# Drains behind TensorE's products carry its signals in the gather stage, and the routing is reordered

**Profiler page.** How to read it: one execution, slowest core, us unless ns; L and a number is a source line. 1 busy time by engine, 2 the same in 40 slices (tenths; PEclk the granted TensorE clock), 3 DMA queues, 4 the chain that set the end, 5 groups by cost and what they waited for, 6 DMA issues and landing times.

```text
span 515.9 us, 7313 instructions
## 1 busy us (share of the span) xinstructions
PE 397.9 (77%) x1927; PEld 269.7 (52%) x1928; DVE 312.3 (61%) x831; ACT 214.9 (42%) x415; POOL 207.1 (40%) x235
## 2 busy tenths in 40 slices
PE   8999999994998987720154740969997777899984
PEld 7888888883998974510022310434443333344453
DVE  3698888888488997740063210567754444577794
ACT  3334455552333666620131310537654343566420
POOL 2011111113200999677336775630056566620420
PEclk9999999997898995765565865799998798999998
DMA  7207443222208440852131121100092111100029
GB/s 180 61 1 185 122 116 94 76 68 79 77 4 246 114 126 1 300 183 54 31 95 46 51 51 41 43 20 2 0 333 77 36 46 46 45 21 1 1 65 250
DMA packets 53020, 43.68 MB, mean 85 GB/s; under 512 B 20686, under 2 KB 45980, under 8 KB 52732
## 3 DMA queue, kind: packets, MB, share of 16 engines
q1 hardware_dynamic: 44276, 32.09, 21.5%
q0 software_dynamic: 4416, 9.05, 6.6%
q10 hardware_dynamic: 4296, 2.15, 1.5%
HBM read 34.86 MB, written 8.42 MB: 84 GB/s over the span
## 4 chain that ended last, share of the span: by engine, by line
PE 35%; issue 28%; another core or an unknown queue 14%; DVE 10%; ACT 6%; DVEq 3%; POOL 2%; POOLq 0%; ACTq 0%
PE P L914 15%; PE P L848 5%; ACT P L1229 3%; DVE BIG L1643 3%; PE P L679 2%; PE P L886 2%; DVE H L1759 2%; POOL rs L547 2%; PE P L763 2%; PE P L1023 1%; PE P L671 1%; PE P L654 1%; PE P L688 1%; DVEq L1637 1%
## 5 line engine op out<-in xcount | busy, mean ns | idle before, releaser
L1643 DVE TENSOR_TENSOR BIG<-BIG,P 128x512 f32 x138 | 94.9, 687 | 102.3 <-ACT P L1229 58.1
L914 PE MATMUL P<-w1T,arena 128*128 x276 | 143.6, 655 | 14.1 <-DVE BIG L1643 9.4
L914 PEld LDWEIGHTS P<-w1T,arena 128*128 128x128 f32 x276 | 52.3, 208 | 70.4 <-issue 69.8
L1229 ACT ACTIVATE P<-P 128x512 f32<-128x512 f32 x138 | 72.6, 580 | 1.2 <-PE P L914 1.2
L594 POOL DMA_INDIRECT XN<-table,arena x60 | 58.6, 977 | 36.1 <-issue 17.4
L1220 ACT COPY arena<-P 128x384 f32<-128x384 f32 (+1 forms) x48 | 22.3, 465 | 107.0 <-remote 59.6
L594 POOL DMA_INDIRECT arena<-table,arena x42 | 39.7, 946 | 56.9 <-PE P L914 39.8
L547 POOL TENSOR_TENSOR rs<-ve,mhalf 123x4 f32<-123x4 f32 x16 | 17.9, 1118 | 107.2 <-DVE ve L1303 107.2
L1064 ACT ACTIVATE arena<-P 128x492 f32<-128x492 f32 x48 | 27.9, 583 | 50.3 <-PE P L636 50.3
L594 POOL DMA_INDIRECT BIG<-table,arena x36 | 35.6, 989 | 22.9 <-remote 11.0
L636 PE MATMUL P<-xh,wh 128*128 128x498 f32 x144 | 42.3, 402 | 0.0
(11 more groups left out here) (239 smaller groups left out, 630.6 us busy)
## 6 DMA issues: line engine op xcount, KB each, us to landing
arena<-kpad SPq DMA_DIRECT2D x16, 492.0 KB, 4.1
XN<-in_L_ffn_w SPq DMA_DIRECT2D x1, 4096.0 KB
arena<-in_x SPq DMA_DIRECT2D x16, 224.0 KB
table<-XN SPq DMA_DIRECT2D x4, 896.0 KB
BIG<-table SPq DMA_DIRECT2D x1, 2048.0 KB
out<-H SPq DMA_DIRECT2D x8, 224.0 KB
out<-H ACTq DMA_DIRECT2D x8, 224.0 KB
BIG<-table SPq DMA_DIRECT2D x1, 1024.0 KB
```

The source lines that it names most:

```text
L914: mm = nc.tensor.matmul(bank[:, :], stat, w1T[:, bass.ds(e * FF, FF)], start=True, stop=True)
L1229: nc.scalar.activation(bank[:, :], bank[:, :], ACT.Silu).then_inc(silu_done, 1)
L1643: v.tensor_tensor(at, at, bank[:, :], ALU.add).then_inc(esum_step, 1)
```

**Starting point.**

| | before |
|---|---|
| time, median of 3 | 522.41 us (521.59 to 522.43) |
| the profiled execution: its own time | 517.68 us |
| its span | 515.9 us |
| mean granted TensorE clock | 0.864 |
| busy PE / DVE / ACT / POOL | 397.9 / 312.3 / 214.9 / 207.1 us |
| chain that ended last | PE 35%, issue 28%, another core or an unknown queue 14%, DVE 10%, ACT 6% |

**Task.**

```python
h = _L0_tok_ref(x, kernel)                 # gated convolution of window 3, scan over time: 64 x 123 x 128
h = h + gelu(long_convolution(_layernorm(h)))
h = h + _L0_ffn_ref(_layernorm(h), gate_weight, w1, w2)

def _L0_ffn_ref(hidden_states, gate_weight, w1, w2):
    x = hidden_states.reshape(-1, D)                          # 7872 x 128
    gate_logits = x @ gate_weight.T
    top_vals, top_idx = jax.lax.top_k(gate_logits, 2)
    routing_w = jax.nn.softmax(top_vals, axis=-1)
    mask = jnp.any(top_idx[:, :, None] == jnp.arange(E)[None, None, :], axis=1)
    h = silu(einsum('td,efd->tef', x, w1))
    counts = jnp.sum(mask, axis=0)
    h_sum = jnp.einsum('tef,te->ef', h, mask)                 # sum over an expert's tokens
    h_mean = h_sum / max(counts, 1)
    y_mean = einsum('ef,edf->ed', h_mean, w2)
    return einsum('tk,tkd->td', routing_w, y_mean[top_idx])
```

**Modification.**

- Matmuls whose signals are raised while rows are gathered lose their `then_inc`; a `drain` of TensorE behind the matmul raises the semaphore instead. This holds for all signals of quarters 2 and 3 of the routing (`past`) and for `group_mm` of every expert group. Transposes of w1, `tile_experts` and group 0's transposes keep the signal on the instruction.
- Quarter 3's norms are all done by ScalarE (16, before 8 on ScalarE and 8 on GpSimd).
- The routing is reordered: the counts of earlier quarters are added to a rank's bank ahead (`counts_behind`), and the transposes of w1 are placed 0-1, 2-7, 8-9, 10-11, 12-15 where they were 0-3, 4-6, 7-15. The codes of the first list come ahead of its experts, and `codes` no longer waits for `eid_ready`.
- SyncE stores quarter 2 and quarter 3 to the table between the clears of `esum`, before behind all of them.
- The last six tiles get signals of their own (`last_transposed`, `last_mm`).

```diff
-NORM_POOL = 8
+NORM_POOL = (8, 8, 8, 0)
...
-        for part, q in ((range(0, 4), 0), (range(4, 7), 1), (range(7, E), 2), ((), 3)):
+        for part, q in ((range(0, 2), 0), ((), 1), (range(2, 10), 2), (range(10, 12), 3)):
...
             clear(7, 8, 16)
+            write_table(2)
             clear(11, 0, 4)
+            write_table(3)
             clear(13, 4, 6)
             clear(15, 6, 8)
-            for g in range(QA, NQ):
-                write_table(g)
...
+            def past(mm, done, routing_half):
+                if routing_half == 0:
+                    mm.then_inc(done, 1)
+                else:
+                    pe.drain().then_inc(done, 1)
...
+            def counts_behind(q, lo, hi):
+                if lo == 0:
+                    pe.wait_ge(count_ready, q)
+                    if q >= 2:
+                        pe.wait_ge(rank_read, q)
+                        pe.wait_ge(bitsT_ready, q)
+                for c in range(lo, hi):
+                    nc.tensor.matmul(PK[q][0:T, :], spread(c, T), samef[:].unsqueeze(1).to_broadcast([128, 4, 128]),
+                                     start=(c == 0), stop=False)
...
-                mm.then_inc(pick_mm, 1)
+                past(mm, pick_mm, q // QA)
...
-                    if q < QA:
-                        mm.then_inc(ring_mm, 1)
-                    elif a % 2 == 1:
-                        mm.then_inc(ring_mm, 2)
+                    past(mm, ring_mm, q // QA)
+                    if q == 2 and a >= 1:
+                        counts_behind(3, 2 * (a - 1), 2 * a)
...
             def codes(nth, bank, HBs, chunks, before):
-                pe.wait_ge(eid_ready, nth)
...
-                mm.then_inc(code_mm, 1)
+                past(mm, code_mm, nth - 1)
...
-                if opens:
-
-                    mm.then_inc(group_mm, 1)
+                if signal is group_mm:
+
+                    pe.drain().then_inc(group_mm, 1)
+                elif signal is not None:
+                    mm.then_inc(signal, 1)
...
-            for m in range(7, 10):
+            codes(1, P[4], HBA, 2 * QA, 0)
+            counts_behind(2, 0, 4)
+            tile_experts(1, NA)
+            for m in range(2, 8):
                 w1_transposes(m)
-            codes(1, P[4], HBA, 2 * QA, 0)
-            load_experts(0, 0)
-            for m in range(10, E):
+
+
+            ranks(2)
+            for m in range(8, 10):
                 w1_transposes(m)
-
-
-            ranks(2)
             bit_transposes(2)
             matches(2)
             picks(2)
             pick_transposes(2)
+            for m in range(10, 12):
+                w1_transposes(m)
             ranks(3)
```

More of the change, by code:

```diff
@@ L43 @@
 QW = QB * E
-NORM_POOL = 8
+NORM_POOL = (8, 8, 8, 0)
+NORM_ACT = [list(range(q * QB, (q + 1) * QB - NORM_POOL[q])) for q in range(NQ)]
 NCHUNK = 2 * NQ
@@ L79 @@
 EARLY_GROUPS = UNROLLED // GG
+TRIPLES = (NT - REGS) // GG
+assert (NT - REGS) % GG == 0
 SPLIT = 112
@@ L294, in build @@
         XP = (P[0], P[1], P[2], P[3], P[6], P[7])
-        total_at, base_at, count_at, eid_at = P[2][:, 400:401], P[2][:, 402:403], P[2][:, 384:384 + E], P[2][0:1, 408:408 + NB]
+        total_at, base_at, count_at = P[2][:, 400:401], P[2][:, 402:403], P[2][:, 384:384 + E]
+        eid_at = (P[0][0:1, 408:408 + NA], P[2][0:1, 408:408 + NB])
         W1_AT, MATCH_AT = {}, {}
         at_ring = 2 * NHB
-        for part, q in ((range(0, 4), 0), (range(4, 7), 1), (range(7, E), 2), ((), 3)):
+        for part, q in ((range(0, 2), 0), ((), 1), (range(2, 10), 2), (range(10, 12), 3)):
             for m in part:
@@ L304, in build @@
                 MATCH_AT[q, a], at_ring = at_ring, at_ring + 1
+        for m in range(12, E):
+            W1_AT[m], at_ring = at_ring, at_ring + 1
         const_in = sem("const_in")
@@ L385, in build @@
         group_mm = sem("group_mm")
+        last_transposed = sem("last_transposed")
+        last_mm = sem("last_mm")
         GT_ready = sem("GT_ready")
@@ L491, in write_table @@
                 sp.wait_ge(xn2_act, g + 1)
-                sp.wait_ge(xn2_pool, g + 1)
+                if NORM_POOL[g]:
+                    sp.wait_ge(xn2_pool, g + 1)
                 for lo, hi in ((0, SPLIT), (SPLIT, T)):
@@ L576, in norms @@
                 pool.wait_ge(rstd2, g + 1)
-                for b in range((g + 1) * QB - NORM_POOL, (g + 1) * QB):
+                for b in range((g + 1) * QB - NORM_POOL[g], (g + 1) * QB):
                     a = nc.gpsimd.tensor_scalar(XN[0:T, b], H[0:T, b], mm2[0:T, 0, b:b + 1],
                                                 rs2[0:T, b:b + 1], ALU.subtract, ALU.mult)
-                a.then_inc(xn2_pool, 1)
+                    if b == (g + 1) * QB - 1:
+                        a.then_inc(xn2_pool, 1)
             norms(0)
@@ L710, in ranks @@
                                           start=True, stop=True)
[L711 to L714, removed]
+                past(mm, count_mm, q // QA)
                 nc.tensor.matmul(bank[0:T, :], trib[0:T, 0:T], mask[0:T, q].unsqueeze(1).to_broadcast([T, 2, QW]),
[L716 to L719, removed]
+                                 start=(q == 0), stop=False)
                 pe.wait_ge(count_ready, q + 1)
@@ L725, in ranks @@
                                  samef[:].unsqueeze(1).to_broadcast([128, 2, 128]), start=False, stop=False)
-                nc.tensor.matmul(bank[0:T, :], identb[0:T, 0:T], OH[0:T, q].rearrange("p k b e -> p (k b e)"),
-                                 start=False, stop=True).then_inc(rank_mm, 1)
+                mm = nc.tensor.matmul(bank[0:T, :], identb[0:T, 0:T], OH[0:T, q].rearrange("p k b e -> p (k b e)"),
+                                      start=False, stop=True)
+                past(mm, rank_mm, q // QA)
                 base = P[q][:, 4:6]
@@ L733, in ranks @@
                 nc.tensor.matmul(P[q][:, 5:6], samef[:], cntP[:, 2 * q:2 * q + 1], start=False, stop=False)
-                nc.tensor.matmul(base, befb[:], cntP[:, 2 * q:2 * q + 2], start=False, stop=True).then_inc(base_mm, 1)
+                mm = nc.tensor.matmul(base, befb[:], cntP[:, 2 * q:2 * q + 2], start=False, stop=True)
+                past(mm, base_mm, q // QA)
             def picks(q):
@@ L753, in bit_transposes @@
                     pe.wait_ge(bitsT_ready, q)
-                nc.tensor.transpose(PK[q][:, 0:T], bits_f[0:T], ident[0:T, 0:T]).then_inc(bits_mm, 1)
+                mm = nc.tensor.transpose(PK[q][:, 0:T], bits_f[0:T], ident[0:T, 0:T])
+                past(mm, bits_mm, q // QA)
             def matches(q):
@@ L762, in matches @@
                     part = slice(a * OG * BITS, (a + 1) * OG * BITS)
-                    mm = nc.tensor.matmul(PR[at % 2][0:T, :], bitsT[part, :], matchb[part, :],
-                                          start=True, stop=True)
-                    if q < QA:
-                        mm.then_inc(ring_mm, 1)
-                    elif a % 2 == 1:
-                        mm.then_inc(ring_mm, 2)
+                    mm = nc.tensor.matmul(PR[at % 2][0:T, :], bitsT[part, :], matchb[part, :], start=True, stop=True)
+                    past(mm, ring_mm, q // QA)
+                    if q == 2 and a >= 1:
+                        counts_behind(3, 2 * (a - 1), 2 * a)
             def pick_transposes(q):
@@ L773, in pick_transposes @@
                     mm = nc.tensor.transpose(P[q][:, h * 128:(h + 1) * 128], Vs[:, h * 128:(h + 1) * 128], ident[:])
-                mm.then_inc(VT_mm, 1)
+                past(mm, VT_mm, q // QA)
             pe.wait_ge(pool_const, 1)
@@ L859, in totals @@
                     mm = nc.tensor.matmul(total_at, samef[:], cntP[:, c:c + 1], start=(c == 0), stop=(c == chunks - 1))
-                mm.then_inc(total_mm, 1)
+                past(mm, total_mm, nth - 1)
             def tile_base(nth):
                 pe.wait_ge(tiles_ready, nth)
-                nc.tensor.matmul(base_at, befe[:], tilesb[:, nth - 1:nth], start=True, stop=True).then_inc(tile_base_mm, 1)
+                mm = nc.tensor.matmul(base_at, befe[:], tilesb[:, nth - 1:nth], start=True, stop=True)
+                past(mm, tile_base_mm, nth - 1)
             def tile_experts(nth, n):
                 pe.wait_ge(ends_ready, nth)
-                nc.tensor.matmul(eid_at[:, 0:n], onef[0:E - 1, 0:1], ends[:, 0:n], start=True, stop=True).then_inc(eid_mm, 1)
+                nc.tensor.matmul(eid_at[nth - 1], onef[0:E - 1, 0:1], ends[:, 0:n], start=True, stop=True).then_inc(eid_mm, 1)
             def codes(nth, bank, HBs, chunks, before):
-                pe.wait_ge(eid_ready, nth)
                 for c in range(chunks):
@@ L888, in g_transposes @@
                     mm.then_inc(group_mm, 1)
+                elif isinstance(g, int) and g > TRIPLES:
+                    mm.then_inc(last_transposed, 1)
             def transposes_of(g):
@@ L903, in load_experts, with expert @@
                 pe.load(words[parity], eid[0:1, bass.ds(block, 1)])
```

(114 more changed lines are left out.)

**Outcome.** The edit cost 2.5% of the run time.

| | before | after |
|---|---|---|
| time, median of 10 runs | 522.23 us (518.14 to 524.79) | 535.10 us (532.88 to 541.72) |
| ratio to before, 95% interval | | 1.0254 (1.0217 to 1.0292) |
| the profiled execution: time, span | 517.68, 515.9 us | 536.56, 534.8 us |
| mean granted TensorE clock | 0.864 | 0.878 |
| busy PE / DVE / ACT / POOL | 397.9 / 312.3 / 214.9 / 207.1 us | 404.7 / 312.1 / 218.6 / 201.9 us |

What follows compares the result with a forecast made beforehand. From 214 to 481 us late matmul signals, not arithmetic or gathers, bound the kernel: 36.7, 31.1, 5.0 and some 20 more, about 90 us. Taking back 50 gives 522 - 50 = 472 us, 8 in 10 between 438 and 520.

Steps and rivals of the forecast that it cites:

- The drain's signal gets through where the matmul's does not: From 214 to 481 us, a drain's signal escapes the delay of matmul signals, some 90 us in all; unproven by profile.
- The drains' bubbles are mostly free: In the expert groups, TensorE needs 2.9 us per group of three, under its gathers' 3.75, so drain bubbles cost little.
- Of about 90 us of late signals, 50 come back: From 214 to 481 us, copies and index list wait about 90 us for late matmul signals; 50 us is gained.
- The rows that the forecast used for TensorE's pace: 119 TensorE instructions, nine to a group, in 38 us: 2.9 us for a group of three at full clock.
- The rival that the forecast named: Drain's signal held up like the matmul's; moved weight transposes add a 5 us wait, for 527 us; slower 0.15.

**Why the prediction was wrong.**

The forecast was 472 us, with 438 to 520 as its range; the kernel took 535.1.

**The main cause of the outcome is the drain behind the first product of each group of three tiles.** With that product's signal put back on the matmul, and all else of the change left in, the kernel takes 517.3 us, level with the kernel before (ratio 1.0008); with only that drain added to the kernel before, it takes 540.1 us, 4.3% more. At full clock a group went from 2.90 to 3.67 us, 0.77 more. From 347.6 to 478.8 us the kernel with the signal put back copies its remaining groups in 131.2 us; the changed kernel needs 145.9 for the same ones (350.5 to 496.4). That is 14.7 of the 17.6 us between the last copies of the two; the other 2.9 are there at the first of these groups.

The 14.7 us do not fall evenly. The first 12 of the 37 steps from group to group, with rows in hand, took 44.2 us with the drain in place of 34.9, and the last nine, with the gathers ending, 29.0 in place of 23.5. The 16 steps between, where GpSimd gathered with pauses of at most 2.7 us, took the same, without the drain (first line, the signal put back) and with it (the changed kernel); columns are busy PE, PEld, DVE, ACT, POOL, then clock:

```profile
382.44:455.27 72.83, 57.79 (x145) 25.24 (x144) 33.05 (x48) 31.12 (x64) 44.82 (x48) 0.88 0.23 69
```

```profile
394.69:467.35 72.66, 54.55 (x144) 22.98 (x144) 32.61 (x49) 31.13 (x64) 43.47 (x46) 0.95 0.21 57
```

This is not sure to hold: with the drain alone in the kernel before, the same 16 steps took 76.7 us in place of 71.7.

**Where the 0.77 us come from.** TensorE's rows and the chain of waits of one group of the changed kernel show it (starts and lengths in us):

```profile
360.29 0.30 PEld L930 LDWEIGHTS P<-w1T,arena 128*128 128x128 f32 x2
360.39 1.02 PE L930 MATMUL P<-w1T,arena 128*128 x2
361.48 0.48 ACT L1251 COPY arena<-P 128x384 f32<-128x384 f32 x1 [1.73 <-PEq L934]
361.92 0.30 PEld L930 LDWEIGHTS P<-w1T,arena 128*128 128x128 f32 x2 [1.33 <-issue]
361.92 1.98 PE L930 MATMUL P<-w1T,arena 128*128 x4 [0.50 <-issue]
```

```profile
361.57 0.06 issue
361.63 0.04 PEldq L930
361.66 0.06 issue
361.72 0.04 PEldq L930
...
361.82 0.05 PEldq L930
361.87 0.05 issue
361.92 0.07 PEld P L930
```

The kernel before, one group, and one of its weight loads:

```profile
361.04 2.74 PE L914 MATMUL P<-w1T,arena 128*128 x6
361.47 0.19 PEld L914 LDWEIGHTS P<-w1T,arena 128*128 128x128 f32 x1 [0.24 <-issue]
```

There, weight loads of a group started 0.24 us after the one ahead had ended, beneath the running product, and the sequencer's register work for the next tile's expert (36 and 46 ns a piece; in the changed kernel the L930 pieces above) ran beneath it too. Behind a drain both wait until the product is complete: register work from 361.5 to 361.9, then the load, then the product, with TensorE idle for 0.50 us by its modelled end. The other 0.26 us are overlap between products: the group's six matmuls take 1.02 and 1.98 us in two parts, where they took 2.74 in one. The Trainium skill, "TensorE: Matmul & The Clock Gate", section "Architectural detail: the array is 16× 32×32, not 1× 128×128", says that TensorE's queue can pull weight loads ahead of matmuls in flight; the trace agrees. Behind the drain no load was pulled ahead: there are 1.33 us without one.

**"The drain's signal gets through where the matmul's does not": this step failed.** The wait before was read rightly as a late signal, but put down to the signal and not to the product. The drain waits for the product's completion, and that is what comes late: the longest drain of the changed kernel took 17.59 us behind a product reported as 1.02 us long. In the kernel before with the drain alone, two copies waited 9.5 and 20.5 us where they had waited 7.2 and 22.0. With a drain that carries no signal behind a product that does, ScalarE's copies waited 19.7 and 12.8 us (the changed kernel's waited 19.4 and 12.9), and the kernel took 533.8 us. Its drains ended 1.4 us after the first of these two copies had begun and together with the start of the second. The drain is not ahead of the signal. The Trainium skill, "Perfetto Trace Analysis", section "Tensor Engine Instruction (MATMUL, LD_WEIGHTS)", says that a matmul's reported end is an estimate from its size, and that its semaphore goes out once PSUM has acknowledged the writes. That fits a product reported as done whose signal and drain are both late; whether it is the acknowledgement that is held here, no run shows.

**"The drains' bubbles are mostly free": this step failed too, and it set the sign.** It compared 2.9 us of TensorE with 3.75 us of gathers for three tiles, which holds only while GpSimd gathers without long pauses: in the 16 steps named above the changed kernel lost nothing. But outside them gathers had run ahead by all their buffers: GpSimd waited 36.9 us for TensorE before 376.9 us in the kernel before, and 45.8 us before 387.5 in the changed one. In such stretches TensorE sets the pace, and its bubbles count in full: 9.4 us over the first 12 steps, 0.78 each. The rows that the forecast used for TensorE's pace, at clock 1.00 with five gathers in 38 us, said so already.

**"Of about 90 us of late signals, 50 come back": none came back.** The waits exist (ScalarE's copies of rows waited 51.4 us in all between 180 and 360 us before, and 53.8 in the changed kernel), and what they hang on was seen but not used: a long unbroken run of gathers. With GpSimd held at its 13th gather until the second list was there, the copy of quarter 2's picks waited 0.8 us in place of 26.3 and the list was ready 31 us sooner. With GpSimd held at gather 42, groups followed 2.90 us apart from 291.9 to 309.3 us. Both kernels lost it again: once gathers ran back to back, waits of 22.6 us returned, twice and a third of 21.9 in the first, once in the second with 12.1 behind it, and they took 529.6 and 529.1 us. The long waits move with the run of gathers; they do not shrink when the gathers come later.

**The rival that the forecast named** was that the drain's signal is held like the matmul's and a moved transpose of w1 adds a wait, for 527 us. Its first half is what happened. The wait at the moved transposes exists (8.6 us for ScalarE's copy at 223.7), but is not what costs: without any drain the kernel with these transposes takes 516.5 us, as before.

**The new order of the routing** brought quarter 2's picks forward by 4.2 us (251.6 for 255.8), with GpSimd's first run of gathers, which began 4.4 and ended 4.2 us sooner (its last gather at 246.3 for 250.5). At the second list it was gone: 280.0 for 279.6 us. The table's store let the gathers go on at 265.4 for 265.3; behind that VectorE waited 3.6 us for the product of the second list's experts (0.7 before) and 4.2 for that of its codes (5.0 before).

**What to carry to other kernels.**

A drain is a stop, not a side road: put on an engine that keeps its pace by preparing the next operation beneath the running one, it costs the preparation each time that engine sets the pace (here 0.77 us a group; 2.5% of the kernel by the ratios, 17.6 us between two profiled executions), and it waits for whatever the operation waits for. Before a signal is moved because it comes late, ask whether the signal or the completion behind it is late; one drain on the old path, timed in the trace, tells it. And whether a stage is bound by its feed is read stretch by stretch: a feeder that sits waiting for free buffers is not the one that sets the pace.

**What the runs showed of the hardware.**

- While GpSimd issued indirect gathers back to back (0.94 us each, one every 1.25 us), another engine or a drain waited long for products of TensorE that the profile has as done. The longest wait of a copy of ScalarE in the kernel before was 26.3 us: the picks of quarter 2 ended at 230.2 us by their rows and were copied at 255.8. For the groups' products the longest was 23.2 us (in the kernel without drains), and three in two kernels were 22.56 or 22.57 us. It is not every product: where gathers set in again for the second list's tiles or behind a hold, at 249 to 307 us, the first wait over 4 us for a group's product began 6 to 15 us later.
- Which product is hit changes where the code is the same. Up to gather 42 the kernel held at gather 42 does what the kernel before does, yet the copy of quarter 2's picks waited 8.8 us for 26.3, and two waits of VectorE, 15.0 and 25.6 us, ended at 241.6 and 267.5 us.
- About half of the long waits ended 3 to 6 us after the gathers had paused. The others ended with gathers still going: at 297.5 us in the kernel before, at 312.6 in the changed one, and the waits of 22.57 us at 289.0 and 313.5 in the one held at the 13th gather. What holds the completions, and what lets them go, stays open; transfers of another kind in the gathers' place were not tried.
- A drain of TensorE lasted from 0.16 to 17.59 us in the changed kernel and up to 20.63 us in the kernel before with the drain alone. In the kernel whose drain carries no signal, the two longest ended within 1.4 us of the signals of the products ahead of them, as far as the start of the waiting copies shows those.
